# Graph attention block: exponentials and the first layer's output written back to PSUM, triangles by a positional select

### Which function is being tuned?

```python
# x: [32, 256, 384], adj: [32, 256, 256]; 32 batches
def layer(h, params):                       # twice (D = 384)
    u = einsum('bid,bjd->bij', h, h) / sqrt(D)
    a = softmax(u, axis=-1)
    delta = a * adjacency_matrix
    attn = delta / (sum(delta, axis=-1, keepdims=True) + 1e-10)
    hl = h @ wl.T + b_l ; hs = h @ ws.T + b_s ; hr = h @ wr.T + b_r
    ctx = (attn * upper) @ hl + diagonal(attn)[..., None] * hs + (attn * lower) @ hr
    o = (ctx - mean) / sqrt(var + 1e-12) * g + beta
    return relu(o)
x = layernorm(x + layer(layer(x)))
x = layernorm(x + masked_attention(x, adj, heads=12))   # softmax over the edges of adj
```

### What does the change do?

Three things are changed. The exponentials of the graph scores are written back in place to `bank_u`, where VectorE's mask reads them; the wait for the earlier transposes moves from ScalarE to VectorE, and the mask now waits for both halves before its first instruction. The float32 ReLU of the first layer's output is written in place to `bank_t`, behind the high part instead of ahead of it. The triangles are taken by `affine_select` instead of a product with a stored 0/1 mask; the two mask tiles and their set-up on GpSimd are gone.

```diff
             def turn_h(t, k):
 
                 act.wait_ge(s_th_pe, NC * (t - 1) + k + 1)
-                f = mixed[:, 0, 0:S] if k == 0 else (mixed[:, 1, 0:S] if k == 1 else self_part[:, 0, 0:S])
-                for dst in (f, hT_b[0][:, k, :]):
+                for dst in (hT_b[0][:, k, :], bank_t[:, 0:S]):
                     nc.scalar.activation(dst, bank_t[:, 0:S], ACT.Relu, bias=b1_col[:, k:k + 1],
                                          scale=g1_col[:, k:k + 1]).then_inc(s_th_f, 1)
 
             def graph_exp(n):
                 act.wait_ge(s_ub, n + 1)
-                wait(act, s_at, n)
-                for i in range(NT):
-                    nc.scalar.activation(expu[:, i, :], bank_u[:, i * S:(i + 1) * S], ACT.Exp, bias=ubias[:, i:i + 1],
+                for i in range(NT):
+                    nc.scalar.activation(bank_u[:, i * S:(i + 1) * S], bank_u[:, i * S:(i + 1) * S], ACT.Exp, bias=ubias[:, i:i + 1],
                                          scale=TEMPER, accum_out=zsum[:, i:i + 1]).then_inc(s_exp, 1)
...
             def turn_h(t, k):
                 dve.wait_ge(s_th_f, 2 * (NC * (t - 1) + k + 1))
-                f = mixed[:, 0, 0:S] if k == 0 else (mixed[:, 1, 0:S] if k == 1 else self_part[:, 0, 0:S])
-                ve.tensor_tensor(hT_b[1][:, k, :], f, hT_b[0][:, k, :], ALU.subtract).then_inc(s_th_lo, 1)
+                ve.tensor_tensor(hT_b[1][:, k, :], bank_t[:, 0:S], hT_b[0][:, k, :], ALU.subtract).then_inc(s_th_lo, 1)
...
             def graph_mask(n, k, count):
 
                 wait(dve, s_self, 2 * n)
+                wait(dve, s_at, n)
                 dve.wait_ge(s_adj[k], count)
-                for i in range(NT):
-                    dve.wait_ge(s_exp, 2 * n + i + 1)
-                    ve.scalar_tensor_tensor(expu[:, i, :], expu[:, i, :], 1.0, adj_in[:, i, :], ALU.mult, ALU.mult,
+                dve.wait_ge(s_exp, 2 * (n + 1))
+                for i in range(NT):
+                    ve.scalar_tensor_tensor(expu[:, i, :], bank_u[:, i * S:(i + 1) * S], 1.0, adj_in[:, i, :], ALU.mult, ALU.mult,
                                             accum_out=ssum[:, i:i + 1]).then_inc(s_em, 1)
...
-            gp.memset(mask_up[:, :], 1.0).then_inc(s_pool_c, 1)
-            pool.wait_ge(s_pool_c, 3)
+            pool.wait_ge(s_pool_c, 2)
             gp.affine_select(out=ident[:, :], in_=ident[:, :], pattern=[[-1, P]], compare_op=ALU.is_equal, fill=0.0,
                              base=0, channel_multiplier=1).then_inc(s_pool_c, 1)
...
                 for part in range(2):
                     blocks = attT[part][:, :, :].rearrange("p j (i q) -> p (j i) q", i=NT)[:, 0::3, :]
-                    for dst, keep in ((up, mask_up), (low, mask_low)):
-                        ins = gp.tensor_tensor(dst[part][:, :, :], blocks,
-                                               keep[:, :].unsqueeze(1).to_broadcast([P, NT, P]), ALU.mult)
+                    for dst, sign in ((up, 1), (low, -1)):
+                        ins = gp.affine_select(out=dst[part][:, :, :], in_=blocks, pattern=[[0, NT], [-sign, P]],
+                                               compare_op=ALU.is_gt, fill=0.0, base=0, channel_multiplier=sign)
                 ins.then_inc(s_cut, 1)
```

More of the change, by code:

```diff
@@ L138, in graph_attention_kernel @@
         ident = sb("ident", [P, P])
-        mask_up = sb("mask_up", [P, P])
-        mask_low = sb("mask_low", [P, P])
         q_bias = sb("q_bias", [P, NC])
@@ L539, in _ @@
             }
-            pe.wait_ge(s_pool_c, 6)
+            pe.wait_ge(s_pool_c, 3)
             pipeline(pe, "pe", lambda t, todo: run(steps, todo))
@@ L697, in constants @@
             def constants(_t, _k):
-                dve.wait_ge(s_pool_c, 6)
+                dve.wait_ge(s_pool_c, 3)
                 for e, col in eps_col.items():
@@ L927, in _ @@
             gp.memset(ident[:, :], 1.0).then_inc(s_pool_c, 1)
-            gp.memset(mask_up[:, :], 1.0).then_inc(s_pool_c, 1)
-            pool.wait_ge(s_pool_c, 3)
+            pool.wait_ge(s_pool_c, 2)
             gp.affine_select(out=ident[:, :], in_=ident[:, :], pattern=[[-1, P]], compare_op=ALU.is_equal, fill=0.0,
                              base=0, channel_multiplier=1).then_inc(s_pool_c, 1)
[L932 to L937, removed]
+            pool.wait_ge(s_pool_c, 3)
             pool.wait_ge(s_setup, 1)
```

### What does the profiler show before the change?

How to read it: one execution, slowest core, us unless ns; L and a number is a source line. 1 busy time by engine, 2 the same in 40 slices (tenths; PEclk the granted TensorE clock), 3 DMA queues, 4 the chain that set the end, 5 groups by cost and what they waited for, 6 DMA issues and landing times.

```text
span 1971.8 us, 43646 instructions
## 1 busy us (share of the span) xinstructions
PE 1865.6 (95%) x14656; PEld 1801.9 (91%) x14656; DVE 1629.3 (83%) x5318; ACT 1262.0 (64%) x3612; POOL 756.2 (38%) x778
## 2 busy tenths in 40 slices
PE   4799999999999999999999999999999999999975
PEld 4799999999999999999999999999999999999964
DVE  4568889888888888888888888888888888888865
ACT  3356667666666666666766666666666676666653
POOL 1323443343433434344334343343434433444331
PEclk9899999999999999999999999999999999999975
DMA  4023322233322233332223332223333222333210
GB/s 147 27 73 84 89 62 58 73 89 81 84 69 69 61 84 81 84 89 62 62 69 89 82 84 71 68 61 83 82 84 89 66 59 68 89 81 84 74 48 25
DMA packets 144548, 147.18 MB, mean 75 GB/s; under 512 B 17596, under 2 KB 144328, under 8 KB 144328
## 3 DMA queue, kind: packets, MB, share of 16 engines
q1 hardware_dynamic: 133424, 131.20, 25.0%
q10 hardware_dynamic: 10904, 13.20, 1.9%
HBM read 56.25 MB, written 12.58 MB: 35 GB/s over the span
## 4 chain that ended last, share of the span: by engine, by line
PE 80%; DVE 15%; issue 2%; ACT 2%; POOL 0%; DMA 0%; ACTq 0%; POOLq 0%; DVEq 0%
PE bank_w L369 41%; PE bank_m L369 10%; PE bank_p L512 7%; PE bank_u L369 7%; PE bank_o L369 5%; PE bank_s L369 5%; DVE normed L818 2%; DVE pT_lo L866 2%; DVE masked L860 2%; DVE normed L804 2%; DVE stats_y L821 2%; PE bank_t L386 1%; PE bank_u L451 1%; PE bank_t L397 1%; PE bank_t L376 1%
## 5 line engine op out<-in xcount | busy, mean ns | idle before, releaser
L659 ACT ACTIVATE prob<-masked,hmin 128x256 f32<-128x256 f32 x768 | 383.8, 503 | 67.3 <-DVE hmin L860 60.0
L860 DVE CUSTOM_DVE_ANT_0 masked<-bank_s,bias_adj 128x256 f32<-128x256 f32 x768 | 292.2, 418 | 63.5 <-PE bank_s L369 60.8
L666 ACT ACTIVATE pT_hi<-bank_p 128x512 f16<-128x512 f32 x384 | 227.8, 593 | 95.3 <-PE bank_p L512 76.9
L866 DVE TENSOR_TENSOR pT_lo<-bank_p,pT_hi 128x512 f16<-128x512 f32 x384 | 262.2, 683 | 12.7 <-ACT pT_hi L666 10.8
L512 PE MATMUL bank_p<-ident,prob 128*128 128x128 f32 x1536 | 242.7, 282 | 23.3 <-DVE pT_lo L866 22.6
L606 ACT ACTIVATE hlrh<-bank_w 128x384 fp32r<-128x384 f32 x256 | 120.8, 484 | 160.2 <-PE bank_w L369 160.2
L958 POOL TENSOR_SCALAR v_rest<-adj_in 128x512 f32<-128x512 f32 x32 | 62.1, 1939 | 398.7 <-issue 398.1
L512 PEld LDWEIGHTS bank_p<-ident,prob 128*128 128x128 f32 x1536 | 178.6, 144 | 36.3 <-issue 29.3
L369 PE MATMUL bank_w<-w_graph0h,hT_ach 128*128 128x384 f32 x576 | 203.8, 354 | 7.3 <-DVE w_graph0l L718 7.1
L369 PE MATMUL bank_w<-w_graph1h,hT_bh 128*128 128x384 f32 x576 | 200.7, 348 | 0.0
L369 PE MATMUL bank_w<-w_graph0l,hT_ach 128*128 128x384 f32 x576 | 195.6, 340 | 0.0
(11 more groups left out here) (200 smaller groups left out, 5880.9 us busy)
## 6 DMA issues: line engine op xcount, KB each, us to landing
x_in<-in_x SPq DMA_DIRECT2D x64, 384.0 KB, 3.2
adj_in<-in_adj SPq DMA_DIRECT2D x96, 256.0 KB, 3.3
q_st<-qk_hi SPq DMA_DIRECT2D x256, 96.0 KB, 2.2
k_st<-qk_hi SPq DMA_DIRECT2D x256, 96.0 KB, 2.3
q_st<-qk_lo SPq DMA_DIRECT2D x128, 96.0 KB, 2.2
k_st<-qk_lo SPq DMA_DIRECT2D x128, 96.0 KB, 2.2
out<-result ACTq DMA_DIRECT2D x32, 384.0 KB, 2.5
prob<-in_L_gnn_Wl SPq DMA_DIRECT2D x2, 192.0 KB, 4.0
```

The source lines that it names most:

```text
L659: nc.scalar.activation(prob[:, h % 2, i, :], masked[:, i, :], ACT.Exp, bias=hmin[:, i, h:h + 1], scale=-1.0, accum_out=hsum[:, i, HEADS[h] ...
L666: nc.scalar.activation(pT_hi[:, h % 2, :, :].rearrange("p j i -> p (j i)"), bank_p[:, :], ACT.Copy).then_inc(s_pt_hi, 1)
L860: ve.tensor_tensor_reduce(masked[:, i, :], bank_s[:, i * S:(i + 1) * S], bias_adj[:, i, :], -SCALE, BIG, ALU.add, ALU.min, hmin[:, i, h:h ...
L866: ve.tensor_tensor(pT_lo[:, h % 2, :, :].rearrange("p j i -> p (j i)"), bank_p[:, :], pT_hi[:, h % 2, :, :].rearrange("p j i -> p (j i)"), ...
```

### How long did it take before?

| | before |
|---|---|
| median of 3 runs | 1975.37 us (1973.06 to 1975.5) |
| profiled execution, its own time | 1973.71 us |
| its span in the profile | 1971.8 us |
| TensorE matmuls busy | 1865.6 us (95%) |
| VectorE busy | 1629.3 us (83%) |
| ScalarE busy | 1262.0 us (64%) |
| GpSimd busy | 756.2 us (38%) |
| chain that ended last | PE 80%, DVE 15%, issue 2%, ACT 2%, POOL 0% |
| mean granted TensorE clock | 0.977 of full speed |

### What did the forecast say?

TensorE, busy 95% of the span, was taken to bound the kernel. A net 0.13 us a batch times 32 batches gave 4 us, so 1975.4 - 4 = 1971 us, 8 times in 10 between 1961 and 1979.

### Faster or slower?

Run time went down by 0.58%.

| | before | after |
|---|---|---|
| median time, five executions each | 1975.37 us (1972.01 to 1976.53) | 1962.76 us (1962.73 to 1963.23) |
| ratio of the times | | 0.9942, 95% interval 0.9929 to 0.9956 |
| profiled execution, its own time | 1973.71 us | 1963.04 us |
| its span | 1971.8 us | 1961.1 us |
| GpSimd busy | 756.2 us | 669.0 us |

The kernel became 0.58% faster by the ratio (the quotient of the two medians alone is 0.9936). The 1971 us forecast had the direction; the gain is 12.6 us by the medians and 10.7 us between the two profiled executions, where 4 us were forecast.

What follows compares the result with a forecast made beforehand.

Steps and rivals of the forecast that it cites:

- The PSUM half does little: Graph exponentials and their mask: little effect, since the mask's new wait finds both exponentials done; ScalarE busy only 64%.
- The two engines take turns at SBUF, and the first addition starts 0.2 to 0.35 us sooner: VectorE's first residual addition stands behind GpSimd's 0.77 us product; a 0.40 to 0.55 us select frees it 0.2 to 0.35 sooner.
- The second addition gives back 0.1 to 0.3 us: GpSimd's select of the low halves, now earlier, can meet VectorE's second residual addition, giving back 0.1 to 0.3 us.
- All of it reaches TensorE: The first addition's extra 0.44 us reaches TensorE, which stood 0.49 us for VectorE at 905.36.
- The upper bound, 14 us were both engines out of each other's way: Had both collisions of GpSimd with VectorE's additions gone: 0.44 us x 32 batches, 14 us saved, time 1961 us.

### Why was the prediction right in its direction and three times too small?

The main cause of the measured gain: VectorE's residual addition of the second layer, which has both of its tensor inputs in SBUF, is issued in 30 of the 32 batches while GpSimd runs the first of its four triangle cuts (those of the next batch's first layer), and it stands until that cut has ended. The cut, a positional select in place of a product with a stored mask, became shorter (0.77 to 0.41 us), the addition with it (0.98 to 0.64 us), and TensorE, which waited for VectorE just behind it, went on earlier: the step from batch to batch fell from 58.20 to 57.87 us at the median. It was shown from both sides. With only the first cut turned back into a product, and the other three left as selects, the addition took 0.97 to 1.00 us again and the kernel 1972.42 us (1974.14 before, on the same chip). With all the slow products kept, but the four of the first layer moved to where they held neither the additions nor the small instruction told of below, the kernel took 1959.43 us (1972.86 before, on the same chip). So the gain does not need GpSimd to work less.

**The PSUM half does little: right.** Alone it gave 1974.21 us against 1974.14, ratio 1.0005 (0.9995 to 1.0014). It did shorten ScalarE's instructions: the graph exponentials from 468 to 442 ns, the float copy of the ReLU from 565 to 531 ns. The ReLU's 34 ns is not all PSUM's: the change also swapped the order of its two instructions, and in both kernels the first of them took 565 to 566 ns. The second took 556 ns into SBUF and 531 ns into PSUM, 25 ns less. All this is a few microseconds of an engine that is busy for 64% of the span, and none that could be measured came through to the end. VectorE's mask took 421 ns from SBUF and 419 ns from PSUM, and with its new wait for both exponentials its idle time before the mask rose only from 0.7 to 1.7 us over the launch. In the Trainium skill, "PSUM — Partial Sum Buffer", section Specifications (TRN2), ScalarE's write is called faster to PSUM than to SBUF. The trace agrees: 26 ns for the exponential, 25 ns for the second instruction of the ReLU.

**The two engines take turns at SBUF, and the first addition starts 0.2 to 0.35 us sooner: right.** It was 0.34 us (0.98 to 0.64), at the upper end, since the select took 0.41 us of the 0.40 to 0.55 allowed for it. (The allowance was said to go from doubling part of the 292 ns of a 128x128 select to doubling all of it; all of it would be 0.58 us.) The Trainium skill, "SBUF — State Buffer", section Who interferes with whom, says that a VectorE instruction with two SBUF inputs contends with a GpSimd instruction that reads SBUF, as an exclusive lock and not as shared bandwidth. The traces agree: in this case the addition took 0.54 to 0.55 us free and 0.98 us behind a cut, and a select that was issued beside an addition took 0.73 us instead of 0.41.

**The second addition gives back 0.1 to 0.3 us: wrong, and this is the step that failed.** The net was put at 0.13 us a batch, 4 us in all. The second addition took 0.54 us in every batch, before and after, so the net was the full 0.33 to 0.34 us a batch, 10.3 us over the launch. The forecast took a meeting of the second addition with an earlier cut for a loss, and followed only GpSimd's own earlier start. But the turns hold GpSimd too: in the batch whose timeline is shown the second cut, issued beside the first addition, was held to 0.73 us, and the third (897.68, 0.41 us) was near its end when the second addition was issued at 897.97. The two did meet, and it cost the addition nothing that shows. It was the fourth cut that then stood (0.74 us), and no wait for it shows in the trace. The order of turns had to be followed through the four cuts, each with the hold that the addition puts on it.

**All of it reaches TensorE: right.** A shorter first addition was to come through to TensorE in full, and the step from batch to batch fell by 0.33 us where the addition fell by 0.34. TensorE's waits for the low part of the attention weights fell from 22.6 us in 37 waits to 8.4 us in 9.

**The upper bound, 14 us were both engines out of each other's way: about right.** The products that were kept out of the way brought 13.4 us by the medians. Part of that is not the collision: its profiled execution has 11.3 us less from the first batch's addition to the last one's, and came to the first one 1.5 us earlier (86.22 to 84.74), the cause of which is open. The bound also counted 32 batches where the cut holds the addition in 30. But one wait that the bound did not name lay close behind. With the products only moved behind the two additions, the last of them met a VectorE instruction on two elements a partition with two SBUF inputs, which went from 151 to 510 ns, and the kernel took 1970.67 us (1974.14 before, on the same chip): most of the gain was gone.

What stays open: the two medians differ by 12.6 us, the profiled executions by 10.7 us, and only the latter was followed through the trace. The five executions of the kernel before lie between 1972.01 and 1976.53 us, those of the kernel after within 0.5 us, so the other 1.9 us are within the spread of the kernel before; 25 further executions of it, on the chip of most of the experiments, have a median of 1974.14 us. Holding the changed kernel's selects until both additions had ended shortened the step to 57.79 us but not the time, 1963.12 us; its trace has a start that is 2.9 us later, with a stretch at a granted clock of 0.50, the lower of TensorE's two, for which no cause was tried. What sets the length of the start is open for every kernel here.

### What carries over to other kernels?

When a VectorE instruction with two SBUF inputs has two durations in the trace (0.54 and 0.98 us here), look at what GpSimd runs at its start: either a shorter GpSimd instruction at that very moment or a wait that moves it brings the difference back, once per round, if TensorE waits behind it. Shortening the other GpSimd instructions brings little: here three of four cuts shortened gave at most 0.16%. Moving one is only good if it does not land on the next VectorE instruction with two SBUF inputs, and a tiny one pays nearly as much as a large one (0.36 us more on 128x2, 0.43 us more on 128x384).

### What was not expected of the hardware?

- The hold hardly shrinks with the VectorE instruction: one on two elements a partition went from 151 to 510 ns when it was issued behind a 0.74 us product.
- On GpSimd a positional select over 128x256 with a strided input takes 0.41 us where the product with a broadcast mask takes 0.74, both free of VectorE; over 128x128 a select took 0.29 us.
- Two VectorE instructions, 256 wide with two tensor inputs, took the same with one input in PSUM as with both in SBUF: 419 against 421 ns for the mask, 424 against 426 for the low part of the first layer's output.
